# Attention scores as plain fp32 matmuls over 64 rows, two heads per step, in place of stacked high and low halves in fp32r over 128 rows

### What is the reference?

```python
# layer 0; L = 1024 positions, NH = 8 heads, CH = 64
u   = group_norm(x) * gn_weight + gn_bias
qkv = einsum('oc,nchw->nohw', qkv_w, u) + qkv_b          # 3 * 512 rows
att = softmax(einsum('nhlc,nhLc->nhlL', q * CH**-0.25, k * CH**-0.25), axis=3)
y   = einsum('nhlL,nhLc->nhlc', att, v)
x   = x + einsum('oc,nchw->nohw', out_w, y) + out_b
# layer 1
qkv = conv1x1(x, w_qkv); agg = conv_grouped(conv_dw5x5(qkv, w_dw), w_pw)
x   = x + conv1x1(relu_linear_attention(concat(qkv, agg)), w_proj)
```

### What does the change do?

The scores become plain fp32 matmuls over the 64 rows of one head, without any split of q and k. One step S now makes the scores of both heads of a pair for a block of queries: both key halves of the first head, then both of the second. The loop goes over 32 pairs of units. The transposes of the first unit stand ahead of the next S, those of the second behind it, and both exponentials behind those. QK results are copied once by ScalarE, with the bias; the VectorE steps LOW and DUP are gone. `pt` has two sets of buffers in place of one.

```diff
-    for t, h in ((1, 0), (1, 1), (0, 0), (0, 1)):
-        out += [("QK", 0, t, h), ("HIGH", 0, t, h), ("LOW", 0, t, h)] + ([("DUP", 0, h)] if t else [])
+    out += [("QK", 0, t, h) for t, h in ((1, 0), (1, 1), (0, 0), (0, 1))]
     out += [("V", tb) for tb in range(QB)]
...
-    out += [("S", 0), ("MAX", 0)]
-    qk_at = {0: (1, 0), 4: (1, 1), 8: (0, 0), 12: (0, 1)}
...
+    out += [("S", 0), ("MAX", 0), ("MAX", 1), ("EXP", 0), ("EXP", 1)]
+    qk_at = {1: (1, 0), 3: (1, 1), 5: (0, 0), 6: (0, 1)}
+    out_at = {DUOS - 3: (0, 1), DUOS - 1: (2, 3)}
+    for m in range(DUOS):
+        j, at = divmod(m, QB)
+        out += [("T", 2 * m, 0), ("T", 2 * m, 1)]
+        if m % 2:
+            out.append(("RECIP", m // 2))
+        if m + 1 < DUOS:
+            out += [("S", m + 1), ("MAX", 2 * m + 2), ("MAX", 2 * m + 3)]
+        out += [("T", 2 * m + 1, 0), ("T", 2 * m + 1, 1)]
+        if m + 1 < DUOS:
+            out += [("EXP", 2 * m + 2), ("EXP", 2 * m + 3)]
+        if m % 2 == 0 and m:
+            c = m // 2 - 1
+            out += [("AV", c), ("SPREAD", c), ("NORM", c)]
+        if j + 1 < PAIRS and at in qk_at:
+            out.append(("QK", j + 1) + qk_at[at])
+        for i in out_at.get(m, ()):
+            out += [("OUT", i), ("BY_VECTOR", ("OUT", i))]
...
-            q_st = sb0("q_st", [P, 2, 2, L], F32R)
-            k_st = sb0("k_st", [P, 2, 2, 2, L], F32R)
+            q_sb = sb0("q_sb", [P, 2, L])
+            k_sb = sb0("k_sb", [P, 2, L])
...
                 elif step[0] == "S":
-                    n = step[1]
-                    j, qb, hd = n // SPAN, n // 2 % QB, n % 2
-                    if n >= 2:
-                        pe.wait_ge(exp_done, n - 1)
+                    m = step[1]
+                    j, qb = divmod(m, QB)
+                    if m:
+                        pe.wait_ge(exp_done, 2 * m)
...
-                    for h in range(2):
-                        for part in range(2):
-                            last = mm(scores[hd][:, h * HALF:(h + 1) * HALF], q_st[:, j % 2, hd, qb * P:(qb + 1) * P],
-                                      k_st[:, j % 2, hd, part, h * HALF:(h + 1) * HALF],
-                                      start=(part == 0), stop=(part == 1))
-                    last.then_inc(scores_full, 1)
+                    for hd in range(2):
+                        for h in range(2):
+                            last = mm(scores[hd][:, h * HALF:(h + 1) * HALF], q_sb[home(hd), j % 2, qb * P:(qb + 1) * P],
+                                      k_sb[home(hd), j % 2, h * HALF:(h + 1) * HALF], start=True, stop=True)
+                            if h == 1:
+                                last.then_inc(scores_full, 1)
...
+                elif kind == "QK":
...
+                    act.wait_ge(product, products(step))
+                    fn((q_sb, k_sb)[t][:, j % 2, h * HALF:(h + 1) * HALF], ps[:], ACT.Identity,
+                       bias=qkb_sb[:, j, t:t + 1]).then_inc(read, 1)
```

More of the change, by code:

```diff
@@ L8 @@
 F32 = mybir.dt.float32
-F32R = mybir.dt.float32r
 ALU = mybir.AluOpType
@@ L24 @@
 UNITS = NHEAD * QB
-SPAN = 2 * QB
+DUOS = UNITS // 2
 GN_EPS = 1e-5
@@ L329, in build @@
             u = sb0("u", [P, CB, L])
-            q_st = sb0("q_st", [P, 2, 2, L], F32R)
-            k_st = sb0("k_st", [P, 2, 2, 2, L], F32R)
+            q_sb = sb0("q_sb", [P, 2, L])
+            k_sb = sb0("k_sb", [P, 2, L])
+            wqk_sb = sb0("wqk_sb", [P, 2, CB, 2, P])
             probs = sb0("probs", [P, 2, L])
-            pt = sb0("pt", [P, 2, QB, 2 * P])
-            wqk_sb = sb0("wqk_sb", [P, 2, CB, 2, P])
+            pt = sb0("pt", [P, 2, 2, QB, 2 * P])
             w_small = sb0("w_small", [P, CB, C])
@@ L340, in build @@
         qpad = sb("qpad", [P, ROWS_QPAD, HP])[:]
+        kv_raw = sb("kv_raw", [P, L])
+        k_t = [sb(f"k_t{s}", [P, QB, P]) for s in range(2)]
         acc = [sb(f"acc{i}", [P, H, W])[:] for i in range(2)]
@@ L345, in build @@
         q_agg = [sb(f"q_agg{i}", [P, L])[:] for i in range(2)]
-        kv_raw = sb("kv_raw", [P, L])
-        k_t = [sb(f"k_t{s}", [P, QB, P]) for s in range(2)]
         v_t = [sb(f"v_t{s}", [P, QB, P + 1]) for s in range(2)]
@@ L370, in build @@
         affine_done, u_by_act, u_by_dve = sem("affine_done"), sem("u_by_act"), sem("u_by_dve")
-        high_done, dup_done = sem("high_done"), sem("dup_done")
         scores_full, max_done, exp_done = sem("scores_full"), sem("max_done"), sem("exp_done")
@@ L501, in group @@
                             last = mm(b[home(hd), 0:2 * P], vy[:, c // 4 + 1, kb * P + hd * CH:kb * P + (hd + 1) * CH],
-                                      pt[:, hd, kb, :], start=(kb == 0), stop=(kb == QB - 1))
+                                      pt[:, c % 2, hd, kb, :], start=(kb == 0), stop=(kb == QB - 1))
                 elif kind == "SPREAD":
@@ L605, in _ @@
                 elif step[0] == "S":
-                    n = step[1]
-                    j, qb, hd = n // SPAN, n // 2 % QB, n % 2
-                    if n >= 2:
-                        pe.wait_ge(exp_done, n - 1)
-                    if n % SPAN == 0:
-                        for which, count in copies(("QK", j, 0, 0), ("QK", j, 0, 1)):
-                            pe.wait_ge(emptied[which], count)
-                        pe.wait_ge(dup_done, 2 * (j + 1))
-                    for h in range(2):
-                        for part in range(2):
-                            last = mm(scores[hd][:, h * HALF:(h + 1) * HALF], q_st[:, j % 2, hd, qb * P:(qb + 1) * P],
-                                      k_st[:, j % 2, hd, part, h * HALF:(h + 1) * HALF],
-                                      start=(part == 0), stop=(part == 1))
-                    last.then_inc(scores_full, 1)
+                    m = step[1]
+                    j, qb = divmod(m, QB)
+                    if m:
+                        pe.wait_ge(exp_done, 2 * m)
+                    if qb == 0:
+                        for which, count in copies(*[("QK", j, t, h) for t in range(2) for h in range(2)]):
+                            pe.wait_ge(emptied[which], count)
+                    for hd in range(2):
[4 more added lines that the diff above has]
+                                last.then_inc(scores_full, 1)
                 elif step[0] == "CONVQ":
@@ L671, in _ @@
                             .then_inc(u_by_act, 1)
-                elif kind == "HIGH":
+                elif kind == "QK":
                     _, j, t, h = step
@@ L697, in _ @@
                     act.wait_ge(product, products(step))
-                    fn(pt[:, n % 2, 0:4, n // 2 % 2 * P:(n // 2 % 2 + 1) * P], ps[:].rearrange("p (a b) -> p a b", b=P),
+                    fn(pt[:, n // 4 % 2, n % 2, 0:4, n // 2 % 2 * P:(n // 2 % 2 + 1) * P], ps[:].rearrange("p (a b) -> p a b", b=P),
                        ACT.Copy).then_inc(read, 1)
@@ L861, in _ @@
                                     vb_rows[:].rearrange("p (j c) -> p j c", j=PAIRS), ALU.add).then_inc(read, 1)
[L862 to L887, removed]
                 elif kind == "MAX":
@@ L895, in _ @@
                     dve.wait_ge(product, products(step))
-                    v.tensor_copy(pt[:, n % 2, 4:8, n // 2 % 2 * P:(n // 2 % 2 + 1) * P],
+                    v.tensor_copy(pt[:, n // 4 % 2, n % 2, 4:8, n // 2 % 2 * P:(n // 2 % 2 + 1) * P],
                                   ps[:].rearrange("p (a b) -> p a b", b=P)).then_inc(read, 1)
```

### Where does the old version spend its time?

The page is one execution under the profiler, slowest core; times in us unless marked ns, Lnnn a source line. Parts: engine busy times, 40 slices in busy tenths (PEclk is TensorE's granted clock), DMA queues, the critical chain, the costliest instruction groups (busy, mean ns, idle before and its releaser), DMA issues. The chain is left out here.

```text
span 611.7 us, 7664 instructions; the slowest of 8 cores (605.8 to 611.7 us)
## 1 busy us (share of the span) xinstructions
PE 571.6 (93%) x3044; PEld 333.1 (54%) x3044; DVE 445.9 (73%) x573; ACT 210.6 (34%) x356; POOL 20.5 (3%) x15
## 2 busy tenths in 40 slices
PE   0799999999999999999999759999999999999996
PEld 0344676666666667875544324454545454545562
DVE  3442677677667766763325949999999999999965
ACT  0310566565555664662204202330313131311010
POOL 0200000520000001000000000000000000000000
PEclk9999999999999999999999969999999999999998
DMA  8840200100000000000002940867157806770005
GB/s 233 261 158 2 103 1 2 34 1 1 1 0 2 1 1 1 0 1 2 0 1 58 206 108 1 202 146 179 36 120 164 208 18 138 160 159 2 1 0 137
DMA packets 14627, 43.56 MB, mean 71 GB/s; under 512 B 4608, under 2 KB 5376, under 8 KB 14208
## 3 DMA queue, kind: packets, MB, share of 16 engines
q1 hardware_dynamic: 13440, 40.98, 27.2%
q10 hardware_dynamic: 1152, 2.10, 1.4%
HBM read 14.42 MB, written 2.10 MB: 27 GB/s over the span
## 5 line engine op out<-in xcount | busy, mean ns | idle before, releaser
L891 DVE TENSOR_REDUCE neg_max<-scores 128x1 f32<-128x1024 f32 x64 | 78.2, 1224 | 41.7 <-PE scores L617 40.0
L956 DVE SCALAR_TENSOR_TENSOR acc<-pad,dw_kv_sb,acc 128x1024 f32<-128x1024 f32 x80 | 102.1, 1276 | 6.3 <-ACT acc L659 6.3
L956 DVE SCALAR_TENSOR_TENSOR side<-pad,dw_kv_sb,side 128x1024 f32<-128x1024 f32 x72 | 91.9, 1276 | 0.0
L529 PE MATMUL bank<-x,w_sb 128*128 128x512 f32 x192 | 85.4, 595 | 2.2 <-ACT k_t L659 1.4
L659 ACT ACTIVATE probs<-scores,neg_max 128x1024 f32<-128x1024 f32 x64 | 71.4, 1116 | 38.6 <-DVE neg_max L891 36.8
L617 PE MATMUL scores<-k_st,q_st 128*128 128x512 f32 x256 | 80.1, 435 | 0.6 <-ACT probs L659 0.6
L490 PE MATMUL bank<-ident,probs 128*128 128x128 f32 x512 | 66.3, 272 | 0.5 <-DVE k_st L876 0.5
L490 PEld LDWEIGHTS bank<-ident,probs 128*128 128x128 f32 x512 | 59.3, 141 | 7.6 <-DVE k_st L876 0.7
L480 PE MATMUL bank<-u,wqk_sb 128*128 128x512 f32 x128 | 60.2, 619 | 3.3 <-ACT u L659 3.3
L633 PE MATMUL scores<-shifted,wq 128*32 128x512 f32 x512 | 58.0, 602 | 1.6 <-DMA shifted<-qpad 1.6
L501 PE MATMUL bank<-pt,vy 128*64 128x256 f32 x512 | 58.8, 382 | 0.6 <-DVE pt L896 0.6
(11 more groups left out here) (80 smaller groups left out, 501.7 us busy)
## 6 DMA issues: line engine op xcount, KB each, us to landing
kv_shifted<-pad SPq DMA_DIRECT2D x112, 144.0 KB, 3.3
shifted<-qpad SPq DMA_DIRECT2D x64, 153.0 KB, 3.4
w_sb<-in_w SPq DMA_DIRECT2D x4, 768.0 KB, 7.7
u<-in_x SPq DMA_DIRECT2D x4, 512.0 KB, 7.6
wqk_sb<-in_w0qk SPq DMA_DIRECT2D x4, 512.0 KB, 8.5
x<-in_x SPq DMA_DIRECT2D x1, 2048.0 KB, 12.2
wproj_sb<-in_wproj SPq DMA_DIRECT2D x1, 2048.0 KB, 18.3
out<-y ACTq DMA_DIRECT2D x8, 256.0 KB, 4.1
```

Source lines behind the costliest of these rows:

```text
L529: last = mm(b[:], w1_sb[:, k, t, :], x1[:, k, h * HALF:(h + 1) * HALF], start=(k == 0), stop=(k == CB - 1))
L891: v.tensor_reduce(neg_max[:, n % 4:n % 4 + 1], scores[n % 2][:], AX_X, ALU.max, negate=True)\
L956: v.scalar_tensor_tensor(dst, pads[d % 2][:, ty:ty + H, tx:tx + W], dw_kv_sb[:, d, taps[i]:taps[i] + 1], so_far, ALU.mult, ALU.add).then_i ...
```

### What were the times without the change?

| | kernel before |
|---|---|
| time, median of 3 runs | 635.49 us |
| the profiled execution: its own time | 613.49 us |
| the profiled execution: span of its slowest core | 611.7 us (cores 605.8 to 611.7) |
| PE (TensorE matmul) busy | 571.6 us, 93% |
| DVE (VectorE) busy | 445.9 us, 73% |
| ACT (ScalarE) busy | 210.6 us, 34% |
| PE busy from 85 to 160, 160 to 235, 235 to 310 us | 75.00, 75.00, 74.25 us |
| granted TensorE clock in those stretches | 1.00, 1.00, 1.00 |
| attention loop, first and last score matmul | 62.6 and 291.2 us |

### What was predicted before the run?

The prediction took TensorE to bound the attention loop. Scores 45 us, waits 12 and the loop's start 1 add about 58 us, giving 693 us, 679 to 706 in 8 cases of 10; slower 0.98.

### What happened to the run time?

Slower: a run takes 3.4% more time than it did.

The kernel after takes 640.74 us (median of 8 runs, 630.13 to 655.23), the kernel before beside it 623.21 us (median of 10, 610.08 to 635.70). The ratio is **1.034, 95% interval 1.032 to 1.037**. The change made the kernel slower, but by much less than was forecast.

The account below looks back on a forecast made before the run.

Parts of the forecast that it names:

- the scores: Score matmuls of the attention loop: eight fp32 records make a pair 3.0 to 3.4 us, adding 45 us over 32 pairs.
- the waits: TensorE in the attention loop, some six pairs without AV or QK products: stands about 2 us each, 12 us.
- the start: Start of the attention loop: the new order adds 1 to 2 us of waiting there.
- price of the old scores: Attention loop before: four fp32r score matmuls cost about 0.9 us a unit, a pair of heads 1.75 to 1.8.
- the strongest way to the other side: Attention loop: both heads' matmuls overlap wholly, waits hidden by shorter VectorE work, 634 us; faster 0.01, within 0.2% 0.01.
- The rest: Removed splits and copies of q and k on VectorE and ScalarE, beside a full TensorE: give back next to nothing.

### Why was the prediction wrong: the scores hardly cost more, the waits came nearly as forecast?

**What bounds the loop.** The prediction said that TensorE bounds the attention loop. That was right before (busy 233.1 of 235.0 us in the loop). After the change it is busy 233.4 of 245.7 us, and in six steps and at the start of the loop it stands and waits for the softmax.

**The step that failed: the scores.** The prediction took eight fp32 records of 0.43 us for a pair of heads, with at most one overlap where the heads meet in program order, so 3.0 to 3.4 us where it gave the kernel before 1.75 to 1.8, and put down 45 us for 32 pairs. Measured, the pair takes 1.93 us: TensorE runs the two heads side by side for their whole length, since one lies on rows 0 to 63 and the other on rows 64 to 127, although all matmuls of the first head stand ahead of those of the second. The trace shows weight loads in twos, 0.43 us apart, and the first head's maximum can't start before both heads are done. With both heads put on the same 64 rows the loads come singly, a pair takes 3.63 us, and the cores of the less disturbed die take 57.6 us longer; that is what the prediction's arithmetic describes. With the heads alternating in program order the kernel took 630.23 us against 630.13. The Trainium skill, "TensorE: Matmul & The Clock Gate", Part 3 (Packing small matmuls), states that small matmuls whose operands start on different row groups run concurrently. This case's trace agrees (1.93 us for eight records, 3.63 us with both heads on the same rows). The same part states that matmuls start and end strictly in program order. Here the trace differs on the start: with two matmuls of one half of the rows and then two of the other in the program, the records start in pairs, which they don't when both heads lie on the same rows, so the later ones start with the first; the measurement decides.

**Its price of the old scores was low too.** It took 1.95 us for a unit less 1.04 for the eight transposes, though 1.04 is how long their records last, and records overlap. From one start to the next, a head's old scores take 1.03 us (163.69 to 164.72), a pair 2.06. Measured this way the new scores, at 1.93, cost no more than the old ones.

**What the prediction had seen of it.** It named full overlap as the strongest way to the other side and gave it 634 us, with one chance in fifty for all outcomes that aren't slower. Full overlap came, but not the other half of that rival: the waits weren't hidden.

**The waits: right in place, somewhat off in size.** The prediction put 12 us on six steps without an AV, QK or output product, about 2 us each, and 1 to 2 on the start. Measured: 12.2 us of waits of the transposes for the exponential, seven of them, 2.6 us at the start and 1.6 us in each of six steps. The six cost 9.6 and not 12 us, since ScalarE's copy, which the prediction put behind the transposes, starts after the first half of them (126.19, the transposes at 125.50); the first head's maximum, which it left out, ends with that copy. The start cost more than forecast, so that the total comes out near 13 partly by luck.

**The main cause of the loss** is the order of the new loop: idle time of TensorE in the loop rose by 10.4 us of the loop's 17.6, nearly all of it these waits. Moving the AV product into three of the empty steps, with the same work, took 3.8 us of waits away and the kernel from 634.52 to 630.45 us. The new loop with the old fp32r scores has 10.8 us of the same waits and is 21.5 us longer in the loop than the kernel before, 7.0 us of that a wait for VectorE's remainder of q, which only this variant has. The 14.5 left, beside 17.6, come with the order of the loop and not with the fp32 matmuls.

**The two parts don't add.** Plain fp32 scores alone, in the loop that makes one head at a time with transposes between, took 677.01 us, 1.11 times the kernel before: a head's scores took 1.91 us, and TensorE never waited. The loop in pairs alone costs the waits. Together they cost 16.6 us of span, since only the loop in pairs puts the two heads next to each other. The price of the new matmuls depended on the other half of the diff.

**The rest.** Outside the loop the kernels differ by 1.0 us, as forecast (VectorE's split and copies of q and k lay beside a full TensorE). In the loop TensorE's busy time grew by 7.2 us, which the prediction doesn't have. It stands with the transposes: the time from a transpose's record to TensorE's next start, waits left out, adds up to 51.7 us from the first to the last score matmul of the kernel before and to 61.4 after, 9.7 more, while the scores take some 3 us less. Some 1.7 us of busy time belong to the lower clock behind the wait at the start (one score step took 2.98 us to its transposes in place of 1.93, one set of transposes 1.57 us in place of 0.97). The new loop with the old scores has 57.6 us for the transposes and 5.5 us more busy time, so more of the growth goes with the loop's order rather than with fp32; why the transposes take longer there stays open.

**The time.** The prediction added 45 + 12 + 1 us, 9%; measured is 3.4%. With the scores' term taken from its own price of the old ones, 1.75 to 1.8 us, and the 1.93 measured, that term is 4 to 6 us and the sum 17 to 19, beside 16.6 measured in the spans. That is nearer than it deserves: by starts the scores' term is nothing, and the transposes' growth fills the place.

### What carries over to other kernels?

Before pricing a matmul on 64 rows, look for its neighbour on the other 64. Here, with that one next in the queue, the two cost about one (1.93 us a pair), even head by head in program order; with transposes that use all rows between them both were paid in full (1.91 us a head). Measure from start to start, not by how long records last. When a loop takes two units at once through a chain scores, maximum, exponential, transposes, each step needs some other product of TensorE behind the scores; count the steps that have none, price each by the exponential behind the later of the maximum and the copy, less the work that is there, and spread the fillers one to a step.

### What did the runs show of the hardware that was not expected?

- TensorE starts a matmul ahead of an earlier one in the program when they use different rows: two then two in the program ran as pairs at 0.43 us a pair of records, four loads within 0.31 us at the start of a step.
- A step of row-half matmuls ends with a weight load that isn't hidden: the next load over all rows starts 0.76 us after the last load of the scores has ended and together with its own matmul (both at 169.02 us, the last score load having ended at 168.26), so eight records take 1.93 and not 1.72 us.
- The wait at the loop's start cost clock. TensorE stood 2.6 us, waiting for the first exponential (busy 1.38 us from 64 to 68), and from 67 to 70 us the granted clock was 0.50, the 1.2 GHz level; the scores there took 3.05 us in place of 1.99. Behind the later waits of 1.6 us it stayed at 1.00, on all eight cores of this execution. The same wait doesn't always cost it: in a second profile of the changed kernel two of the eight cores stayed at 1.00 behind 2.6 us. Nor does a busy loop always keep it: with both heads on the same rows, core 7 ran at 0.50 from 218.5 to 228.5 us, busy all the time, some 2 us after a wait of 1.4 us. The kernel after, core 2, and the last line core 7 with both heads on the same rows (stretch; its length; busy us and instructions of PE, PEld, DVE, ACT, POOL; granted clock, DMA share, GB/s):

```profile
64.00:68.00 4.00, 1.38 (x8) 1.27 (x8) 2.36 (x2) 2.73 (x5) 0.00 (x0) 0.87 0.83 311
67.00:70.00 3.00, 3.00 (x11) 1.71 (x11) 0.69 (x1) 1.09 (x3) 0.00 (x0) 0.50 0.60 238
72.00:76.00 4.00, 2.39 (x17) 1.51 (x17) 3.21 (x6) 3.29 (x6) 0.00 (x0) 1.00 0.00 0
218.50:228.50 10.00, 10.00 (x29) 4.84 (x29) 3.14 (x3) 2.79 (x5) 0.00 (x0) 0.50 0.01 2
```
